# Routing of a two-layer hybrid network: the list of tokens per expert built with one product per pick, row operand spread by ScalarE

**Trace summary.** The page is one execution under the profiler, slowest core; times in us unless marked ns, Lnnn a source line. Parts: engine busy times, 40 slices in busy tenths (PEclk is TensorE's granted clock), DMA queues, the critical chain, the costliest instruction groups (busy, mean ns, idle before and its releaser), DMA issues. The chain is left out here.

```text
span 1972.9 us, 32641 instructions
## 1 busy us (share of the span) xinstructions
PE 1750.6 (89%) x8298; PEld 974.6 (49%) x8299; DVE 1341.7 (68%) x2703; ACT 809.7 (41%) x1644; POOL 792.7 (40%) x773
## 2 busy tenths in 40 slices
PE   6979999999998567599999999599975799999997
PEld 3533443444342457266666666344543466666664
DVE  4648888888783357677777777348887567676774
ACT  2424666666666113033333333346761233333332
POOL 4331111111111005156666666134540466666663
PEclk9988999999999895599999999799985899999998
DMA  4662332433320675322222222400113222222222
GB/s 127 161 140 74 94 99 71 100 84 80 98 69 17 209 233 187 123 46 43 47 44 46 43 48 43 109 1 7 58 65 131 56 43 48 43 45 45 47 43 29
DMA packets 116268, 152.83 MB, mean 77 GB/s; under 512 B 17696, under 2 KB 98336, under 8 KB 113120
## 3 DMA queue, kind: packets, MB, share of 16 engines
q1 hardware_dynamic: 79776, 106.28, 19.3%
q0 software_dynamic: 31808, 37.32, 11.8%
q10 hardware_dynamic: 4608, 8.39, 1.2%
HBM read 86.47 MB, written 56.69 MB: 73 GB/s over the span
## 5 line engine op out<-in xcount | busy, mean ns | idle before, releaser
L501 DVE TENSOR_REDUCE a_mx<-a_p_sn 128x1 f32<-128x512 f32 (+3 forms) x640 | 371.2, 632 | 88.6 <-PE a_p_sn L540 61.4
L474 ACT ACTIVATE a_Pt<-a_p_st 128x512 f32<-128x512 f32 (+2 forms) x624 | 306.3, 576 | 191.2 <-PE a_p_st L554 177.1
L1202 ACT ACTIVATE e_y<-e_yb,e_wt 128x256 f32<-128x256 f32 x142 | 72.2, 508 | 505.7 <-DVE e_yb L1229 503.0
L1162 PE MATMUL e_p_y<-w,e_hT 128*128 x1136 | 270.4, 381 | 2.0 <-ACT e_hT L1196 2.0
L1141 PE MATMUL e_p_g<-w,e_tT 128*128 x568 | 270.7, 599 | 0.0
L1141 PE MATMUL e_p_l<-w,e_tT 128*128 x568 | 267.9, 594 | 0.0
L1162 PEld LDWEIGHTS e_p_y<-w,e_hT 128*128 128x128 f32 x1136 | 216.2, 191 | 92.4 <-issue 66.7
L537 PE MATMUL a_p_sn<-Kst,Qst 96*128 96x512 bf16 (+3 forms) x768 | 248.0, 343 | 7.2 <-DMA Qst<-qk_parts 5.7
L450 POOL TENSOR_SCALAR_AFFINE_SELECT a_Pt<-a_Pt 128x512 f32<-128x512 f32 x128 | 81.6, 637 | 418.7 <-ACT a_Pt L474 418.7
L554 PE MATMUL a_p_st<-Qst,Kst 99*128 99x512 bf16 (+3 forms) x768 | 214.4, 332 | 15.2 <-ACT a_Pt L474 12.5
L1053 POOL DMA_INDIRECT xs<-t_rows,token x142 | 143.5, 1011 | 134.5 <-DVE r_used L1006 83.7
(11 more groups left out here) (211 smaller groups left out, 2534.8 us busy)
## 6 DMA issues: line engine op xcount, KB each, us to landing
qk_parts<-a_part SPq DMA_DIRECT2D x64, 192.0 KB, 2.7
a_Vst<-V SPq DMA_DIRECT2D x16, 512.0 KB, 16.5
o_rows<-a_OT ACTq DMA_DIRECT2D x32, 256.0 KB, 2.1
a_Ot<-o_rows SPq DMA_DIRECT2D x32, 256.0 KB, 3.4
w<-in_mlp SPq DMA_DIRECT2D x16, 512.0 KB, 4.2
R<-in_mlp_b SPq DMA_DIRECT2D x16, 512.0 KB, 8.2
Kst<-qk_parts SPq DMA_DIRECT2D x16, 384.0 KB
Qst<-qk_parts SPq DMA_DIRECT2D x16, 384.0 KB
```

Of the source, the lines that this page charges most:

```text
L474: act.activation(weights(kb, slice(h, h + n), a, b), p_st[:, i % RING, 0:n * (b - a)].rearrange("p (n w) -> p n w", n=n), ACT.Exp, scale=D ...
L501: dve.tensor_reduce(mx[:, hs[0]:hs[-1] + 1, place], p_sn[:, (s + k) % RING, 0:w * len(hs)].rearrange("p (h w) -> p h w", w=w), AX.X, ALU.m ...
L1162: mm = pe.matmul(p_y[:, s, 0:D], hT[:, s, k * P:(k + 1) * P], g["w2"][:, bass.ds(e, 1), k, :].rearrange("p a n -> p (a n)"), start=(k == 0 ...
```

**Timings so far.**

| what | value |
|---|---|
| median of 3 runs | 1978.02 us (1974.34 to 1983.2) |
| the profiled execution: its time, its span | 1974.66 us, 1972.9 us |
| TensorE matmuls busy | 1750.6 us, 89% |
| VectorE busy | 1341.7 us, 68% |
| ScalarE, GpSimd busy | 809.7 us, 792.7 us |
| first routing: block entered, last logits matmul ended | 784.4 us, 783.3 us |
| first routing: TensorE busy from 784 to 801 us | 1.03 us of 17.00 |
| first routing: TensorE, VectorE busy from 801.8 to 820.4 us | 16.62 us, 15.13 us of 18.60 |
| granted clock of TensorE, 784 to 832 us | 0.50 |
| second routing: block entered, first product of a pick, first transpose of the experts | 1492.28 us, 1511.50 us, 1538.42 us |
| dependent VectorE operation in the routing, start to start: of 256 elements, of 64, of 8 | 0.46 us, 0.23 us, 0.20 us |
| dependent scan of 256 elements, start to start | 0.72 us |
| one-hot group on VectorE, start to start: tile compare, row compare, first mark, second mark | 0.37, 0.60, 0.37, 0.28 us |
| PE weight loads of 8 picks; start of one such group to the next | 1.71 us; 2.06 us |
| ScalarE copy of 256, of 512 elements (experts) | 0.36 us, 0.59 us |
| GpSimd: one indirect gather, gap to the next | 0.95 us, 0.30 us |
| the whole routing list done (last product), first, second routing | 820.3 us, 1528.1 us |

**Computes.**

```python
logits = t @ gate_w + gate_b                 # t: 4096 x 256, gate_w: 256 x 8
top_v, top_i = jax.lax.top_k(logits, 2)      # two experts for each token
probs = jax.nn.softmax(top_v, axis=-1)
w = jnp.zeros((T, E), t.dtype).at[jnp.arange(T)[:, None], top_i].set(probs)
def body(acc, ew):                           # over the 8 experts
    w1, b1, w2, b2, we = ew
    h = _swiglu(t @ w1 + b1)
    return (acc + we[:, None] * (h @ w2 + b2), None)
```

**Modification.**

1. `gate_b` is loaded in `scale_rows`, once, and kept for both routings, instead of at the start of each `rank`.
2. The counts: the exclusive sum within a column of partitions and the sum over earlier columns are both added up in PSUM, from the picks and from a running sum of them that VectorE scans; the number of tiles of each expert is got by rounding instead of by comparing with 32 tile starts.
3. The slots of both picks are reduced in one operation of 512 elements.
4. Each pick carries one number (a 16-bit code read as bf16), so that there is one marked one-hot and one product of 71 columns for each column of picks. The row number is spread by ScalarE over 128 places, the compare then runs over contiguous rows, and the weights of TensorE are contiguous. Tile one-hots are made two groups ahead.
5. After the last product VectorE first takes the token and the pick out of the code; the list of experts is computed behind them.
6. The weights of the first two tiles are gathered in `rank`, between and behind the two gathers of rows.
7. In `constants`, `tile_starts`, `place`, `row`, `ramp_tile` and `ramp_row` go; a code table of 64 elements comes. `ramp_tile` is made by GpSimd at the start of each `rank`.

```diff
@@ scale_rows
+            sp.dma_start(g["gb"][:, :], g["gate_b"].partition_broadcast(P)).then_inc(c_in, 16)
...
@@ rank, sync
-            sp.dma_start(gb[:, :], g["gate_b"].partition_broadcast(P)).then_inc(c_in, 16)
...
-            sp.wait_ge(w_out, 16)
@@ rank, scalar
+            act.wait_ge(slots_done, 1)
+            for k in range(Q // QQ):
+                if k >= 2:
+                    act.wait_ge(row_done, k - 1)
+                act.copy(spread[:, k % 2], slot_row[:, QQ * k:QQ * (k + 1)].unsqueeze(2).to_broadcast([P, QQ, P])
+                         ).then_inc(spread_done, 1)
@@ rank, vector
-            dve.wait_ge(c_in, 16)
...
+            dve.wait_ge(picks_done, 1)
+            dve.tensor_tensor_scan(so_far[:, :, :].rearrange("p e i -> p (e i)"), g["ones"][:, 0:E * NT],
+                                   picks[:, :, :].rearrange("p e i -> p (e i)"), 0.0, ALU.mult, ALU.add
+                                   ).then_inc(far_done, 1)
...
-            link(dve.tensor_copy(tot[:, :, :], p_c[:, 1, 0:E * NT].rearrange("p (e i) -> p e i", e=E)))
-            link(dve.tensor_tensor_scan(cum..., tot...))
-            link(dve.tensor_tensor(cum[:, :, :], cum[:, :, :], tot[:, :, :], ALU.subtract))
-            link(dve.tensor_reduce(cnt[:, 0, :], tot[:, :, :], AX.X, ALU.add))
-            link(dve.tensor_tensor(cmp, cnt[:, 0, :]..., g["tile_starts"]..., ALU.is_gt))
-            link(dve.tensor_reduce(cnt[:, 1, :], cmp, AX.X, ALU.add))
+            link(dve.tensor_copy(upto[:, 1:E + 1], p_e[:, 0:E]))
+            link(dve.tensor_tensor(cnt[:, 0, :], upto[:, 1:E + 1], upto[:, 0:E], ALU.subtract))
+            link(dve.tensor_scalar(cnt[:, 0, :], cnt[:, 0, :], 1.0 / P, 0.5 - 0.5 / P, ALU.mult, ALU.add))
+            link(dve.tensor_scalar(cnt[:, 0, :], cnt[:, 0, :], ROUND, None, ALU.add))
+            link(dve.tensor_scalar(cnt[:, 1, :], cnt[:, 0, :], ROUND, None, ALU.subtract))
...
-            link(dve.tensor_tensor(cum, cum, cnt[:, 4, :].unsqueeze(2)..., ALU.add))
-            link(dve.tensor_tensor(cum, p_c[:, 0, ...], cum, ALU.add))
+            link(dve.tensor_tensor(cum, p_c[:, 0:E * NT]..., cnt[:, 4, :].unsqueeze(2)..., ALU.add))
             for r in range(2):
-                link(dve.tensor_tensor(work[:, :, :], oh[r][:, :, :], cum..., ALU.mult))
-                link(dve.tensor_reduce(slot[:, r * NT:(r + 1) * NT], work[:, :, :], AX.X, ALU.add))
+                dve.tensor_tensor(chosen[:, r], oh[:, r], cum..., ALU.mult).then_inc(chain, 1)
+            link(dve.tensor_reduce(slot[:, :], chosen..., AX.X, ALU.add))
...
-            for k in range(Q // QQ):
-                (wait inv_done, k - 1 from k = 2 on)
-                dve.tensor_tensor(in_tile[:, s], slot_tile[:, at]..., g["ramp_tile"][:, :, :], ALU.is_equal)
-                dve.tensor_tensor(in_row[:, s], slot_row[:, at].unsqueeze(1).to_broadcast([P, P, QQ]),
-                                  g["ramp_row"][:, :, :], ALU.is_equal).then_inc(row_done, 1)
-                dve.tensor_tensor(marked[:, s, 0], in_tile[:, s], g["place"]..., ALU.mult)
-                dve.tensor_scalar(marked[:, s, 1], in_tile[:, s], g["row"][:, 0:1], None, ALU.mult)
+            def tiles_of(k):                       # in_tile[:, k % 2], waits mark_done >= k - 1
+                dve.tensor_tensor(in_tile[:, s], slot_tile[:, at]..., ramp_tile[:, :, :], ALU.is_equal)
+            def rows_of(k):
+                dve.wait_ge(spread_done, k + 1)
+                dve.tensor_tensor(in_row[:, k % 2], spread[:, k % 2], g["ramp"][:, :].unsqueeze(1).to_broadcast([P, QQ, P]),
+                                  ALU.is_equal).then_inc(row_done, 1)
+            def marks_of(k):
+                dve.tensor_tensor(marked[:, s], in_tile[:, s], g["marks"][:, at]..., ALU.mult).then_inc(mark_done, 1)
+            tiles_of(0)
+            tiles_of(1)
+            for k in range(Q // QQ):
+                if k >= 2:
+                    dve.wait_ge(inv_done, k - 1)
+                marks_of(k)
+                rows_of(k)
+                if k + 2 < Q // QQ:
+                    tiles_of(k + 2)
+            dve.wait_ge(inv_done, Q // QQ)
+            coded = p_inv[:, 0:MT].bitcast(I32)
+            dve.tensor_scalar(g["token"][:, :], coded, 16, T - 1, ALU.logical_shift_right, ALU.bitwise_and)
+            dve.tensor_scalar(g["pick"][:, :], coded, 16, 2 * T - 1, ALU.logical_shift_right, ALU.bitwise_and)
...
@@ rank, tensor
-            pe.matmul(p_c[:, 0, 0:E * NT], g["before"][:, :], flat, start=True, stop=True)
-            pe.matmul(p_c[:, 1, 0:E * NT], g["onesb"][:, :], flat, start=True, stop=True).then_inc(counts_done, 1)
+            pe.matmul(p_c[:, 0:E * NT], g["beforem"][:, :], picks, start=True, stop=False)
+            pe.wait_ge(far_done, 1)
+            pe.matmul(p_e[:, 0:E], g["onesb"][:, :], so_far[:, :, NT - 1], start=True, stop=True)
+            pe.matmul(p_c[:, 0:E * NT], g["onesb"][:, :], so_far, start=False, stop=True).then_inc(counts_done, 1)
...
-                mm = pe.matmul(p_inv (2 x 71 columns), in_row[:, s, :, q % QQ], marked[:, s, :, :, q % QQ], ...)
+                mm = pe.matmul(p_inv[:, 0:MT], in_row[:, s, i, :], marked[:, s, :, i], start=(q == 0), stop=(q == Q - 1))
@@ rank, gpsimd
+            pool.iota(ramp_tile[:, :, :], pattern=[[1, MT], [0, QQ]], ...).then_inc(ramp_done, 1)
             pool.wait_ge(token_done, 1)
-            for j in range(2):
-                gather_rows(pool, g, t_dram, j)
+            gather_rows(pool, g, t_dram, 0)
+            pool.wait_ge(pick_done, 1)
+            pool.wait_ge(w_out, 16)
+            gather_weight(pool, g, w_dram, 0)
+            gather_rows(pool, g, t_dram, 1)
+            gather_weight(pool, g, w_dram, 1)
@@ experts, gpsimd, load(j): the weights of tiles 0 and 1 are no longer gathered here
```

More of the change, by code:

```diff
@@ L8 @@
 I32 = mybir.dt.int32
+I16 = mybir.dt.int16
 ALU = mybir.AluOpType
@@ L800, in _ @@
             link(dve.reciprocal(inv[:, 1, :], root[:, 1, :]))
-            dve.wait_ge(c_in, 32)
+            dve.wait_ge(c_in, 48)
             def normalise(j):
@@ L824, in _ @@
         def _(pe):
-            pe.wait_ge(c_in, 32)
+            pe.wait_ge(c_in, 48)
             def logits(j, s):
@@ L862, in rank @@
     b1 = g["R"][:, :, :].rearrange("p t d -> p (t d)").rearrange("p (e n) -> p e n", e=E)
-    gb = mem.sb("gb", [P, E])
     L = mem.sb("L", [P, NT, E])
     work = mem.sb("work", [P, NT, E])
-    oh = [mem.sb(f"oh{r}", [P, NT, E]) for r in range(2)]
+    oh = mem.sb("oh", [P, 2, NT, E])
+    chosen = mem.sb("chosen", [P, 2, NT, E])
     best = mem.sb("best", [P, 4, NT])
     picks = mem.sb("picks", [P, E, NT], BF16)
-    tot = mem.sb("tot", [P, E, NT])
+    so_far = mem.sb("so_far", [P, E, NT], BF16)
     cum = mem.sb("cum", [P, E, NT])
-    cnt = mem.sb("cnt", [P, 6, E])
+    upto = mem.sb("upto", [P, E + 1])
+    cnt = mem.sb("cnt", [P, 5, E])
     tiles = mem.sb("tiles", [P, MT, E])
@@ L877, in rank @@
     slot_row = mem.sb("slot_row", [P, Q], BF16)
-    in_row = mem.sb("in_row", [P, 2, P, QQ], BF16)
+    ramp_tile = mem.sb("ramp_tile", [P, MT, QQ], BF16)
+    spread = mem.sb("spread", [P, 2, QQ, P], BF16)
+    in_row = mem.sb("in_row", [P, 2, QQ, P], BF16)
     in_tile = mem.sb("in_tile", [P, 2, MT, QQ], BF16)
-    marked = mem.sb("marked", [P, 2, 2, MT, QQ], BF16)
+    marked = mem.sb("marked", [P, 2, MT, QQ], BF16)
     used = mem.sb("used", [P, MT])
-    row = mem.sb("row", [P, 3, MT])
-    code = mem.sb("code", [P, MT], I32)
+    row = mem.sb("row", [P, 2, MT])
     wT = mem.sb("wT", [Q, P])
@@ L888, in rank @@
     p_w = mem.ps("p_w", [P, 512])
[L889 to L894, removed]
+    p_c = mem.ps("p_c", [P, 512])
+    p_e = mem.ps("p_e", [P, 512])
+    p_inv = mem.ps("p_inv", [P, 512])
+    chain, = (mem.sem(s) for s in ("chain",))
+    diff_done, exp_done, picks_done, far_done, counts_done = (
+        mem.sem(s) for s in ("diff_d", "exp_d", "picks_d", "far_d", "cnt_d"))
+    b_in, ramp_done, slots_done, spread_done, row_done, tile_done, mark_done, inv_done, token_done, pick_done = (
+        mem.sem(s) for s in ("b_in", "ramp_d", "slots_d", "spread_d", "row_d", "tile_d", "mark_d", "inv_d", "token_d", "pick_d"))
     w_done, wt_done, wT_done, w_out = (mem.sem(s) for s in ("w_d", "wt_d", "wT_d", "w_out"))
@@ L923, in link @@
                 dve.wait_ge(chain, count[0])
-            dve.wait_ge(c_in, 16)
+            dve.memset(upto[:, 0:1], 0.0)
             link(dve.tensor_tensor(L[:, :, :], p_l[:, 0:NT * E].rearrange("p (i e) -> p i e", e=E),
-                                   gb[:, :].unsqueeze(1).to_broadcast([P, NT, E]), ALU.add))
+                                   g["gb"][:, :].unsqueeze(1).to_broadcast([P, NT, E]), ALU.add))
             rev = g["rev"][:, :].unsqueeze(1).to_broadcast([P, NT, E])
@@ L964, in _ @@
                                           op0=ALU.mult, op1=ALU.subtract))
```

(109 more changed lines are left out.)

20 lines of the change are left out of this document (5 added, 15 removed).

**After the run.** New time over old: 0.9843, so faster.

| | before | after |
|---|---|---|
| median | 1977.99 us (4 runs) | 1948.27 us (4 runs, 1947.26 to 1953.56) |
| ratio | | 0.9843, 95% interval 0.9824 to 0.9861 |
| profiled execution: time, span | 1974.66, 1972.9 us | 1949.15, 1947.3 us |

The kernel got 29.7 us faster by the medians, 25.6 us by the spans of the two profiled executions. The predicted time was 1951 us.

What follows compares the result with a forecast made beforehand. The prediction took the dependent chain of the two barrier-separated routing phases, not TensorE, as the limit: 11.8 us for one routing, 23.6 for two, 26.7 with the constants, giving 1951 us, range 1942 to 1961.

Steps and rivals of the forecast that it cites:

- the terms of the chain: Both routing phases: bias 2.5, counts 2.2, products 5.1 and tail 2.0 us make 11.8 us a routing, besides the constants.
- the products: 64 one-hot products of each routing: 1.4 us a group instead of 2.06, 11.3 us instead of 16.6, 5.3 us gained.
- the tail: Last product to experts: gather 0.5 us sooner, weight wait of 3.8 us gone, 2.5 us more gathers; about 2.0 us.
- The claim beneath it: Routing phases: barriers separate them from the experts, so nearly every microsecond off their chain comes off the end.
- The rival: Experts' loop 0.2 us slower on each of 142 tiles, row compare at twice its price: 1990 us; slower given 0.02.
- The start: Constants at kernel start: two large iotas (3.07 us) and small ones go; about 3.1 us earlier start, once.
- The bias: Start of each routing: VectorE no longer waits for the bias load; 2.5 us gained a routing.
- The counts: Scans, copies, reduces and compares over 256 elements go or become 8-element operations; slots come 2.2 us sooner a routing.
- a ring: Product loop: VectorE's fill and TensorE's eight products over two buffers set the 2.06 us group; fill falls 1.62 to 1.34.
- The tiles made ahead: Before the products of each routing: tile one-hots made in advance cost 0.2 us at the start.
- The ScalarE spread and the contiguous rows: Product loop: ScalarE's spread, estimated 1.05 us for 1024 elements, hides beneath; the row compare keeps its 0.60 us.

**Why the prediction was right, and which term it misread.**

The main cause of the 29.7 us is that both routing phases became shorter, by 14.0 and 13.8 us in the two traces, and that nothing hid it from the experts behind them. The largest part is the loop of 64 one-hot products: 16.6 us before, 10.3 after, twice. Before, TensorE's products of 142 columns set its pace; with 71 columns VectorE's work on the one-hots does. With that loop alone put back the two routings grew by 6.4 and 6.1 us, and the kernel took 1962.98 us, 0.9887 of the kernel before on the same chip, where the whole change has 0.9843.

- The time and the direction: 1951 us were forecast by adding the terms of the chain (11.8 us a routing, 3.1 at the start), and 1948.27 was measured. In the traces the same terms gained 30.9 us where 26.7 were forecast; most of the 4.2 us between them are in the products (2.1) and the tail (1.5). The claim beneath it, that between barriers every microsecond of the chain comes off the end, held up to the experts: the products put back, or the weights put back behind the barrier, appeared in full in the stretch up to the experts. The rival, an experts' loop slower by 0.2 us a tile and a row compare at twice its price, did not come: the stretch from the experts' first transpose to the second routing grew by 0.5 us and the one from the second to the end shrank by 1.6, and the row compare kept its 0.68 us.
- The start: 3.1 us forecast, 3.16 measured (the first load is issued at 4.08 us instead of 7.24). The iotas were on the path since the barrier waited for GpSimd.
- The bias: 2.5 us a routing forecast, 2.5 measured. Not counted was that the load moved to `scale_rows` is waited for there: VectorE idles 0.80 us for it, once.
- The counts (the chain from the add of the bias to the row of each slot): 2.2 us forecast, 2.5 measured. Operations of 8 elements cost 0.20 us each and those of 256 cost 0.46, and so the count of each was enough for the sum.
- The products, the step that was misread: the prediction took the old group (the one-hots and products of 8 columns of picks, 2.06 us) as a ring of VectorE's fill (1.62 us) and TensorE's eight products, led with the shorter fill, and gave the halved columns no price of their own. The description of the kernel before says that TensorE has little work in the routing phases; in these 16.6 us it was the limit. With 142 instead of 71 columns in each product, and all of VectorE's new, shorter work kept, the 64 products took 16.34 us; TensorE was busy through all of them, at 0.255 us a product and 2.02 us a group, and VectorE waited 0.60 us for it in each group. So the shorter fill alone gains next to nothing: the 0.3 us from 16.6 to 16.34 are in the main TensorE's own, whose products followed each other 0.252 us apart with contiguous weights, where it was 0.257. The 6.1 us from 16.34 to 10.26 needed the halved columns, and the shorter fill has its part only behind them: with 71 columns and one more VectorE operation of 0.28 us, a fill as long as the old one, the group was 1.61 us and the products took 12.08. Of the 6.4 us the halved columns are thus worth 4.5 alone, and the shorter fill 1.8 on top. The size came out near (5.3 us forecast) since the new limit was read rightly, VectorE's 0.37 + 0.60 + 0.37 us, 1.33 measured. That eight products of 71 columns fit beneath it was not worked out; they took 1.19 us. The forecast took 1.4 us where the sum gives 1.34, and the last two groups, with no tiles to make, take 1.10 and 1.18 us.
- The tiles made ahead: 0.2 us forecast at the start of the products, 0.2 and 0.27 measured.
- The ScalarE spread and the contiguous rows: the prediction gave them no gain and no cost, and that held. With the rows compared straight from the slots in the old layout and no ScalarE work, the products took 10.38 us instead of 10.26, and the kernel 1948.13 us in its one run. ScalarE's copy was estimated at 1.05 us and took 1.04.
- The tail: 2.0 us forecast, 2.8 measured from the last product to the experts. With the first weights gathered behind the barrier again it is 2.3 and 2.0 us longer, the rest is the token taken straight out of the code (first gather 0.55 us sooner). The forecast's own terms, 0.5 + 3.8 - 2.5, give 1.8 and not 2.0. Two of them were mis-sized. The gain behind the barrier was counted from the old weight gather, 3.8 us before the first transpose, but the transpose came 4.5 and 4.7 us behind the barrier and now comes 0.2 us behind it: 4.3 and 4.5 us. The two gathers added ahead of the barrier were charged at 2.5 us and delayed it by 2.1 and 2.3 us behind the first row gather. Both together leave 2.2 us.

What the old products paid was not the number of columns alone. At the same granted clock of 0.50 (the level of 1.2 GHz), eight products of 142 columns that lie 8 bf16 elements apart in memory took 2.02 us, and with the columns side by side at most 1.11 us, less than eight products of 71 columns at the old distance (1.19 us). The Trainium skill, SBUF — State Buffer, under "Door 1: The DMA port swizzle", says that SBUF is read in lines of 16 bytes and that each access which goes to a new line is slower; 8 elements of bf16 are 16 bytes, and the two runs agree with it. That the line is the mechanism these runs don't separate from other effects of the distance, and eight weight loads at the same distance took only 0.97 us instead of 0.91.

In the side-by-side layout VectorE had to repeat one value along the inner axis, and its compare of 568 elements rose from 0.45 to 0.74 us. By the Trainium skill, VectorE: DVE Perf Modes, "What auto-detection actually checks", a two-source operation gets the doubled rate if every tensor is 16-bit with a step of one, forward or backward; the trace agrees, in that the same 568 bf16 elements cost 1.6 times as much once one operand's step is zero.

What stays open: why the first attention and its projection take 604 to 615 us for the same instructions. No run was made on it.

**What to carry to other kernels.**

Where two engines pass buffers back and forth, ask for each engine alone what floor it sets: TensorE showed busy for all of the 16.6 us here, and with the other side alone shortened the products still took 16.34 us. Between barriers, add up the start-to-start times of the dependent operations: such a sum gave 26.7 us of the 30.9 in the traces. A gather whose result is needed first behind a barrier is worth its place in front of it: here it delayed the barrier by 2.1 us and the work behind it still began 2.2 us sooner.

**What the runs showed of the hardware that was not expected.**

- The columns of a product's moving operand, 16 bytes apart, nearly doubled its time: 0.255 us for 142 bf16 columns, against at most 1.11 / 8 = 0.14 us for the same number side by side. Even half the number at that distance took longer than all of them side by side: 1.19 us for eight products of 71 columns, at most 1.11 for eight of 142.
- The same distance in the weights cost little: eight loads took 0.97 us instead of 0.91, with the products of 71 columns between them, and inside a group these followed each other 0.132 to 0.133 us apart instead of 0.125. TensorE had time to spare there, so the loop paid 0.1 us for it.
- ScalarE spread 64 x 128 bf16 values in eight copies of 1.04 us beside VectorE, whose row compare took 0.68 to 0.69 us with the copies running or not.
